# Projections in the ring of the score banks, one order for every step, and GpSimd's work moved: a transformer layer on one core

## The chip, the cores and the metric

The kernel runs on one core of a Trainium2 chip. The metric is the time of one execution on the device in microseconds (us); lower is better. Engines are named as in the profile: PE is TensorE (matmuls; PEld its weight loads), DVE is VectorE, ACT is ScalarE, POOL is GpSimd, and SP is SyncE, which issues the DMAs.

## What is computed

A layer with adaptive layer norm, in fp32, on x of shape (4, 1024, 256), with 16 heads of 16 columns. The second half is a recurrence over the four batches as time steps. Cut to what matters:

```python
mod = (silu(c) @ wmod).reshape(4, 6, 1, 256)
sa, ca, ga, sb, cb, gb = (mod[:, n] for n in range(6))
ga, gb = ((2 * (g >= 0) - 1) * maximum(abs(g), 0.25) for g in (ga, gb))
h = layernorm(x) * (1 + ca) + sa
Q, K, V = heads(h @ Wq.T + bq), heads(h @ Wk.T + bk), heads(h @ Wv.T + bv)
probs = softmax(Q @ K.T / 4) * where(arange(1024) == 0, 0.5, 1.0)
x = x + ga * ((probs @ V).merged() @ Wo.T + bo)
h = layernorm(x) * (1 + cb) + sb
for t in range(4):
    f = sigmoid(h[t] @ wf.T + c @ uf.T + bf)
    i = sigmoid(h[t] @ wi.T + c @ ui.T + bi)
    g = tanh(h[t] @ wc.T + c @ uc.T + bc)
    c = f * c + i * g
out = x + gb * tanh(h @ wo.T + c @ uo.T + bo)
```

## The kernel before

Each batch is a phase of 64 steps (`STEPS`): eight pairs of heads (`GROUPS`) by eight tiles of 128 keys (`KT`). Of the four phases the first prepares the second batch beside its attention (`qkv`), the two middle ones also finish the batch before (`post`), and the last only finishes. A prologue stands before them, a tail behind.

In a step TensorE makes four tiles of transposed scores (`exponents`, L459 to L469, into the banks `scoresT`), whose exponentials ScalarE writes to `probs` (L704). It also makes four tiles of scores of the head pair 13 steps on (`max_scores`, L434, L445, into the banks `scores`), whose row maxima VectorE takes (L823): they go into that pair's exponents later. Then it multiplies the probabilities of two steps before with the values (`weigh_values`, L487, into `acc`). The two heads of a pair stand on different rows of the array, so two neighbouring score tiles run side by side.

A step has at most one more piece, here called a projection (`fill`, L528), by the plan of the phase (`of_steps`, L121): at step 2 of each eight `norm` (the attention output transposed, L548, divided by VectorE, L932 to L936) and at step 4 `maxT` (the maxima transposed, L551; GpSimd splits them first, L1283 to L1289, at step 3). From step 3 on, in the middle phases: oT, wo, hT (14 to 17), qk and v (19 to 33), h2T (35 to 39), gates and pre (40 to 61). oT, hT and h2T are four transposes of 128 columns (L521); qk, v, wo, pre and a gate are products over 256 or, with the cell state, 512 rows (L502 to L504, L512 to L514), every one in three parts of high and low words. ScalarE reads out maxT, oT, hT, h2T, qk and the gates; VectorE reads out norm, v, wo and pre (`BY_ACT`, L92).

PSUM has eight banks: four `scoresT`, three `scores` and `acc`. The `scores` banks go round by tile number (L444, L445). A projection takes the next turn in the ring of the four `scoresT` banks (`turn_of_banks`, L149; `take_turn`, L448), between the transposed tiles; only in the last phase, once no more maxima are made (`maxima_run`, L228), do projections take `scores` banks (`late`). In the step behind a projection the order is therefore another:

```python
for n in range(4 if ph.in_a_row(i) else 2):
    exponents(ph, i, n)
...
    weigh_values(ph, i)
if not ph.in_a_row(i):
    for n in (2, 3):
        exponents(ph, i, n)
```

ScalarE's loop (`steps`, L768) follows that order. VectorE's (L1017) takes in each step the four maxima, then reads out the projection, then does its other work: the first norm's statistics (steps 4 to 7), moments (8, 9) and application (12 to 15), the same for the second norm (20 to 23, 24 and 25, 28 to 31), and the gates' products (`keep_cell`, `sum_gates`, L900, L911). `norm_moments` (L855) ends with the sum of variance and epsilon (L863), for which GpSimd waits before it takes the power (`inverse_deviation`, L1250).

GpSimd splits the transformed features into words (L1170), adds residuals (L1266), and in the first phase prepares what the later ones need: from step 36 on (`PREPARE_POST`), one item a step, it splits eight weights (L1180), starts the cell (L1209) and limits the eight rows of gates (`limit_gates`, L1216, five operations each). VectorE waits for the end of that before the second phase (L1118).

Of the kernel before, what the change touches and what calls it, by code (L numbers as in the profile page):

```python
# [21 lines left out]
ALU = mybir.AluOpType  # L22
# [51 lines left out]
PREPARE_POST = 36  # L74
# [20 lines left out]
class Phase:  # L95
# [8 lines left out]
    def __init__(self, b, base, split_base, qkv, post, plan=None):  # L104
# [10 lines left out]
        late = [(name, k) for i, name, k in self.plan if i is not None and not maxima_run(self, i)]  # L115
        self.late = late
# [32 lines left out]
    def turn_of_banks(self):  # L149

        if self.by_turns:
            return []
        at = {i: (name, k) for i, name, k in self.plan}
        ring = []
        for i in range(STEPS):
            ring += [4 * i + n for n in range(4)]
            if i in at and at[i] not in self.late:
                ring.append(at[i])
        assert all(isinstance(user, int) for user in ring[-TURNS:])
        return ring  # L160

    def in_a_row(self, i):

        return i - 1 not in self.at or self.at[i - 1] in self.late

    def turn(self, user):

        n = self.ring.index(user)
        return (n - len(self.ring)) % TURNS, self.ring[n - TURNS] if n >= TURNS else None
# [33 lines left out]
def phases():  # L203

    before = Phase(-1, (0, 0), 0, True, False, PROLOGUE)
    first = Phase(0, before.end(), 4, True, False)
    start, one = first.end(), Phase(1, (0, 0), 0, True, True)

# [4 lines left out]
    def mid(b):  # L213
        return Phase(b, *between(b), True, True)

    last = Phase(BATCH - 1, *between(BATCH - 1), False, True)
# [4 lines left out]
def freed(m, n):  # L221


    before = 4 * STEPS - 1
    return n - (BANKS if m >= BANKS else m + 1 + (before - m % BANKS) % BANKS) + 1


def maxima_run(ph, i):  # L228

    return ph.qkv or i < STEPS - LEAD  # L230
# [8 lines left out]
def adaln_layer(nc, x, w_all, cols_in, rows_in, cT, wmod_in, pieces, x1_spill, pre_spill, out):  # L239
    ctx = ExitStack()  # L240
    with ctx:
# [168 lines left out]
        def bank(ph, name, k):  # L410

            if ph.by_turns:
                return turns[ph.places[sum(ph.order[name, k])]]
            if (name, k) in ph.late:
                return scores[ph.late.index((name, k)) % BANKS]
            return scoresT[ph.turn((name, k))[0]]
# [14 lines left out]
        def _(pe):  # L431
            mm = nc.tensor.matmul

            def max_scores(ph, i, n):  # L434
# [9 lines left out]
                wait_past(pe, scores_used, freed(m, 4 * (STEPS * ph.b + LEAD) + m))  # L444
                mm(scores[m % BANKS][:, :], q_of(slot, h)[0:STACK, kt * P:(kt + 1) * P],  # L445
                   k_of(slot, h)[0:STACK, kh * HALF:(kh + 1) * HALF], start=True, stop=True).then_inc(scores_full, 1)

            def take_turn(ph, user):  # L448

                place, prior = ph.turn(user)  # L450
                if prior is None:
                    wait_past(pe, exp_done, 4 * STEPS * ph.b - TURNS + place + 1)
                elif isinstance(prior, int):
                    wait_past(pe, exp_done, 4 * STEPS * ph.b + prior + 1)
                else:
                    wait_read(ph, *prior)
                return scoresT[place]

            def exponents(ph, i, n):  # L459
# [8 lines left out]
                mm(take_turn(ph, 4 * i + n)[:, :], k_of(slot, h)[0:ROWS, kt * P:(kt + 1) * P],  # L468
# [59 lines left out]
            def fill(ph, name, k):  # L528
                n = [(a, c) for _, a, c in ph.plan].index((name, k))
                if (name, k) in ph.late:  # L530
                    turn = ph.late.index((name, k))
                    if turn < BANKS:

                        pe.wait_ge(scores_used, 4 * STEPS * BATCH)
                    else:
                        wait_read(ph, *ph.late[turn - BANKS])
                elif not ph.by_turns:
# [155 lines left out]
        def _(act):  # L693
            run = nc.scalar.activation

            def exponentials(ph, i, tiles):
# [3 lines left out]
                for n in tiles:  # L700
                    h, qh = T_ORDER[n]
                    m = 4 * i + n
                    act.wait_ge(scoresT_full, 4 * STEPS * ph.b + m + 1)
                    run(probs[:, step % (LAG + 1), h, qh * HALF:(qh + 1) * HALF], scoresT[ph.turn(m)[0]],  # L704
# [63 lines left out]
            def steps(ph, prior):  # L768
                for i in range(STEPS):
                    first_tiles = 4 if ph.in_a_row(i) else 2  # L770
                    exponentials(ph, i, range(first_tiles))
                    if i % KT == LAG - 1 and (prior or i >= KT):
                        evacuate_output(ph, i // KT)
                    exponentials(ph, i, range(first_tiles, 4))
# [39 lines left out]
        def _(dve):  # L814
            v = nc.vector

            def maximum(ph, i, n):
# [5 lines left out]
                v.tensor_reduce(max_half[:, hp % 2, col:col + 1], scores[m % BANKS][:, :], AX.X,  # L823
# [31 lines left out]
            def norm_moments(which, n, th):  # L855
# [301 lines left out]
        def _(pool):  # L1157
# [58 lines left out]
            def limit_gates(n, b):  # L1216

                if (n, b) == (0, 0):
                    pool.wait_ge(bias_in, 48)
                    pool.wait_ge(act_read, before.read("mod_rows", 3))  # L1220
                gate, sign, done = mod_rows[:, n, b, :], ga_bo[:, :], 5 * (BATCH * n + b)
# [6 lines left out]
                g.tensor_scalar(gate, gate, 0.25, 1.0, ALU.max, ALU.mult).then_inc(gate_rows, 1)  # L1228
                pool.wait_ge(gate_rows, done + 4)
                g.tensor_tensor(gate, gate, sign, ALU.mult).then_inc(gate_rows, 1)  # L1230
# [309 lines left out]
```

## Time and profile before

| | |
|---|---|
| median of 3 runs | 1070.92 us (1067.97 to 1077.85) |
| the profiled execution | 1076.62 us, its span 1074.8 us |
| busy share of the span | PE 94%, DVE 78%, ACT 61%, POOL 27% |
| mean granted TensorE clock | 0.965 of full speed |

The span runs from the first to the last instruction of the profiled execution; the time also holds what lies around it. Matmuls are pipelined and their ends are modelled, so a busy PE need not be at its peak: the steps are read by the start times of their instructions. The first phase begins at 85.55 us, the second at 295.11, the third at 525.29, the last at 772.11 (starts of the first transposed tile).

### The profile page before, as it was taken

The page shows a single profiled execution, that of the slowest core. Times are in us where ns is not written, and L with a number is a line of the kernel's source. Part 1 is how long each engine was busy: PE and PEld are TensorE (multiplying, and loading weights), DVE is VectorE, ACT ScalarE, POOL GpSimd, SP SyncE. Part 2 cuts the span into 40 slices and gives each one's busy share as a digit, 9 for nine tenths or more (in the row PEclk, how much of TensorE's full clock was granted, in tenths as well). Part 3 has the DMA queues.
Part 4 walks back from the last instruction along what each step waited for, and adds up shares of the span by engine and source line. Part 5 has one row for each costly group of instructions (what it writes and reads, how often), then busy time and mean ns, then how long its engine had stood idle before and what let it go on. Part 6 is the DMA issues. An engine that isn't in the chain of part 4 may idle for free.

```text
span 1074.8 us, 16565 instructions
## 1 busy us (share of the span) xinstructions
PE 1014.9 (94%) x5840; PEld 508.4 (47%) x5840; DVE 833.5 (78%) x1540; ACT 654.1 (61%) x1231; POOL 292.8 (27%) x398
## 2 busy tenths in 40 slices
PE   5999999997999999999999999999999999999893
PEld 4654344432344445454344454555444335554783
DVE  6478987886899888888899888676788997631578
ACT  3105777675775776767677767555676777566142
POOL 4110144368153441200444423010341112101600
PEclk9867999998999999999999999999999999999897
DMA  6823124121330241111412331021212110001504
GB/s 239 174 88 76 31 67 132 51 64 29 106 57 20 98 140 51 57 55 56 115 31 70 104 115 29 30 64 46 70 36 71 31 31 3 9 33 52 232 1 157
DMA packets 58146, 78.56 MB, mean 73 GB/s; under 512 B 20816, under 2 KB 39120, under 8 KB 57040
## 3 DMA queue, kind: packets, MB, share of 16 engines
q1 hardware_dynamic: 57872, 77.11, 24.3%
q8 instruction: 47, 0.77, 0.3%
q10 hardware_dynamic: 192, 0.39, 0.3%
q14 instruction: 35, 0.29, 0.1%
HBM read 44.97 MB, written 27.26 MB: 67 GB/s over the span
## 4 chain that ended last, share of the span: by engine, by line
PE 82%; DVE 10%; POOL 3%; DMA 2%; issue 2%; ACT 1%; ACTq 0%; SPq 0%; DVEq 0%; POOLq 0%
PE acc L487 22%; PE scoresT L468 17%; PE scores L445 16%; PE scoresT L502 5%; DVE max_half L823 5%; PE scoresT L503 4%; PE scoresT L504 4%; PE scoresT L512 2%; PE scoresT L521 2%; PE scoresT L514 2%; PE scoresT L513 2%; PE scoresT L548 1%; PE scores L502 1%; PE scores L504 1%; PE scores L503 1%
## 5 line engine op out<-in xcount | busy, mean ns | idle before, releaser
L823 DVE TENSOR_REDUCE max_half<-scores 128x1 f32<-128x512 f32 x1024 | 645.2, 683 | 149.1 <-PE scores L445 147.7
L704 ACT ACTIVATE probs<-scoresT 128x512 f32<-128x512 f32 x1024 | 545.7, 600 | 196.1 <-PE scoresT L468 195.0
L445 PE MATMUL scores<-stack 48*128 48x512 f32 x1024 | 292.2, 443 | 16.7 <-DVE max_half L823 13.4
L487 PE MATMUL acc<-probs,v_now 128*32 128x512 f32 x2048 | 274.2, 608 | 0.0
L468 PE MATMUL scoresT<-stack 51*128 51x512 f32 x1024 | 265.4, 480 | 2.1 <-ACT probs L704 1.6
L468 PEld LDWEIGHTS scoresT<-stack 51*128 51x128 f32 x1024 | 107.4, 186 | 220.8 <-ACT probs L704 183.6
L445 PEld LDWEIGHTS scores<-stack 48*128 48x128 f32 x1024 | 140.7, 191 | 126.9 <-DVE max_half L823 112.1
L1283 POOL TENSOR_SCALAR max_parts<-neg_max 128x16 bf16<-128x16 f32 x31 | 6.3, 204 | 279.8 <-DVE neg_max L832 279.7
L487 PEld LDWEIGHTS acc<-probs,v_now 128*32 128x32 f32 x2048 | 40.8, 108 | 79.3 <-issue 48.3
L502 PE MATMUL scoresT<-f_hi,w_hi 128*128 128x512 f32 x134 | 61.6, 459 | 4.5 <-DVE f_lo L894 4.5
L503 PE MATMUL scoresT<-f_lo,w_hi 128*128 128x512 f32 x134 | 55.3, 413 | 0.0
L504 PE MATMUL scoresT<-f_hi,w_lo 128*128 128x512 f32 x134 | 55.3, 413 | 0.0
L765 ACT ACTIVATE gates<-scoresT,cols 128x512 f32<-128x512 f32 x24 | 16.5, 688 | 55.3 <-PE scoresT L504 55.3
L512 PE MATMUL scoresT<-w_hi,f_hi 128*128 128x256 f32 x160 | 48.1, 300 | 0.0
L1177 POOL TENSOR_TENSOR f_lo<-whole,f_hi 128x512 fp32r<-128x512 f32 x36 | 46.0, 1279 | 3.0
L1166 POOL TENSOR_SCALAR parts<-whole 128x512 fp32r<-128x512 f32 x28 | 17.3, 617 | 105.4 <-ACT whole L746 97.5
L746 ACT ACTIVATE whole<-scoresT,cols 128x512 f32<-128x512 f32 x31 | 21.3, 688 | 39.3 <-PE scoresT L504 39.3
L513 PE MATMUL scoresT<-w_lo,f_hi 128*128 128x256 f32 x160 | 44.5, 278 | 0.0
L514 PE MATMUL scoresT<-w_hi,f_lo 128*128 128x256 f32 x160 | 44.4, 277 | 0.0
L1175 POOL TENSOR_SCALAR f_hi<-whole 128x512 fp32r<-128x512 f32 x36 | 22.2, 618 | 72.8 <-ACT whole L737 50.5
L502 PEld LDWEIGHTS scoresT<-f_hi,w_hi 128*128 128x128 f32 x134 | 26.3, 197 | 28.2 <-issue 19.9
L1168 POOL TENSOR_TENSOR parts<-whole,parts 128x512 fp32r<-128x512 f32 x28 | 35.9, 1281 | 2.3
(220 smaller groups left out, 980.3 us busy)
## 6 DMA issues: line engine op xcount, KB each, us to landing
stack<-halves SPq DMA_DIRECT2D x378, 64.0 KB, 2.9
halves<-parts SPq DMA_DIRECT2D x32, 512.0 KB, 2.8
x<-in_x SPq DMA_DIRECT2D x4, 1024.0 KB, 7.9
xn<-in_x SPq DMA_DIRECT2D x3, 1024.0 KB, 5.9
x_spill<-x SPq DMA_DIRECT2D x3, 1024.0 KB, 4.4
pre_spill<-attn SPq DMA_DIRECT2D x12, 256.0 KB, 2.0
stack<-pre_spill SPq DMA_DIRECT2D x3, 1024.0 KB, 7.4
probs<-x_spill SPq DMA_DIRECT2D x12, 256.0 KB, 9.8
```

The source lines that it names most:

```text
L445: mm(scores[m % BANKS][:, :], q_of(slot, h)[0:STACK, kt * P:(kt + 1) * P], k_of(slot, h)[0:STACK, kh * HALF:(kh + 1) * HALF], start=True, ...
L468: mm(take_turn(ph, 4 * i + n)[:, :], k_of(slot, h)[0:ROWS, kt * P:(kt + 1) * P], q_of(slot, h)[0:ROWS, qh * HALF:(qh + 1) * HALF], start=T ...
L487: one = mm(acc[j:j + 32, :], v_now[:, kt, head * VW:head * VW + 32], probs[:, step % (LAG + 1), h, qh * HALF:(qh + 1) * HALF], start=(kt = ...
L502: mm(dst, w1, hi[:, dt, :], start=begin, stop=False)
L503: mm(dst, w1, lo[:, dt, :], start=False, stop=False)
L504: one = mm(dst, w2, hi[:, dt, :], start=False, stop=end)
L512: mm(by_token(dst)[:, c, :], f_hi[:, dt, t], w_hi[:, u, dt, :], start=(dt == 0), stop=False)
L513: mm(by_token(dst)[:, c, :], f_hi[:, dt, t], w_lo[:, u, dt, :], start=False, stop=False)
L514: one = mm(by_token(dst)[:, c, :], f_lo[:, dt, t], w_hi[:, u, dt, :], start=False, stop=(dt == DT - 1))
L704: run(probs[:, step % (LAG + 1), h, qh * HALF:(qh + 1) * HALF], scoresT[ph.turn(m)[0]], ACT.Exp).then_inc(exp_done, 1)
L823: v.tensor_reduce(max_half[:, hp % 2, col:col + 1], scores[m % BANKS][:, :], AX.X, ALU.max).then_inc(scores_used, 1)
L1177: g.tensor_tensor(f_lo[:, dt, half], whole[:, k % 2, :], f_hi[:, dt, half].bitcast(F32), ALU.subtract).then_inc(split_features, 1)
```

## The change

Projections leave the `scoresT` banks, which then hold transposed tiles alone (tile number modulo four). They go into one ring with the score tiles, over the three `scores` banks, in the order in which TensorE makes them; the ring runs on from phase to phase (`turns_before`). In every step TensorE makes four transposed tiles, a pair of score tiles, the values, a pair of score tiles and the projection, and ScalarE takes four exponentials in a row. On GpSimd the preparing work of the first phase begins at step 2 instead of 36 with the weights and the cell's start; the gates' rows are limited from step 40 on, each in two halves (three operations, then two). The sum of variance and epsilon goes from VectorE to GpSimd.

```diff
-PREPARE_POST = 36
+SPLIT_WEIGHTS = 2
+LIMIT_GATES = 40
...
     def turn_of_banks(self):
...
-        for i in range(STEPS):
-            ring += [4 * i + n for n in range(4)]
-            if i in at and at[i] not in self.late:
+        for i in range(STEPS - LEAD if self.b < 0 else 0, STEPS if self.b < BATCH else 0):
+            if maxima_run(self, i):
+                ring += [4 * i + n for n in range(4)]
+            if i in at:
                 ring.append(at[i])
...
+    def place_in_ring(self, user):
+        return (self.turns_before + self.ring.index(user)) % BANKS
...
             def max_scores(ph, i, n):
...
-                wait_past(pe, scores_used, freed(m, 4 * (STEPS * ph.b + LEAD) + m))
-                mm(scores[m % BANKS][:, :], q_of(slot, h)[0:STACK, kt * P:(kt + 1) * P],
+                mm(take_turn(ph, m)[:, :], q_of(slot, h)[0:STACK, kt * P:(kt + 1) * P],
...
             def take_turn(ph, user):
...
+                n = ph.ring.index(user)
+                if n < BANKS:
+                    wait_past(pe, scores_used, ph.tiles_before(ph.ring[0]) - BANKS + n + 1)
+                elif isinstance(ph.ring[n - BANKS], int):
+                    pe.wait_ge(scores_used, ph.tiles_before(ph.ring[n - BANKS]) + 1)
                 else:
-                    wait_read(ph, *prior)
-                return scoresT[place]
+                    wait_read(ph, *ph.ring[n - BANKS])
+                return scores[ph.place_in_ring(user)]
...
-                mm(take_turn(ph, 4 * i + n)[:, :], k_of(slot, h)[0:ROWS, kt * P:(kt + 1) * P],
+                m = 4 * i + n
+                wait_past(pe, exp_done, 4 * STEPS * ph.b + m - TURNS + 1)
+                mm(scoresT[m % TURNS][:, :], k_of(slot, h)[0:ROWS, kt * P:(kt + 1) * P],
...
                 for i in range(STEPS):
-                    for n in range(4 if ph.in_a_row(i) else 2):
+                    for n in range(4):
                         exponents(ph, i, n)
...
-                    if not ph.in_a_row(i):
-                        for n in (2, 3):
-                            exponents(ph, i, n)
...
             def norm_moments(which, n, th):
...
-                dve.wait_ge(mean_ready[which], 2 * n + th + 1)
-                v.tensor_scalar(var_eps[:, which, 4 * th:4 * th + 4], mean_var[:, which, 4 * th:4 * th + 4, 1], EPS,
-                                None, ALU.add).then_inc(var_ready[which], 1)
...
-            def limit_gates(n, b):
+            def limit_gates(n, b, half):
...
-            def prepare_post(n):
-                weights = UC + 1 - WO
+            def prepare_post(i):
+                n, weights = i - SPLIT_WEIGHTS, UC + 1 - WO
...
-                if n < weights:
+                if 0 <= n < weights:
                     split_weight(1 if WO + n < WX else 2, WO + n)
                 elif n == weights:
                     start_cell()
-                elif n <= weights + 2 * BATCH:
-                    limit_gates(*divmod(n - weights - 1, BATCH))
+                n = i - LIMIT_GATES
+                if 0 <= n < 4 * BATCH:
+                    limit_gates(n // (2 * BATCH), n // 2 % BATCH, n % 2)
...
             def inverse_deviation(which, n, th):
+                pool.wait_ge(mean_ready[which], 2 * n + th + 1)
+                four = slice(4 * th, 4 * th + 4)
+                g.tensor_scalar(var_eps[:, which, four], mean_var[:, which, four, 1], EPS, 1.0, ALU.add,
+                                ALU.mult).then_inc(var_ready[which], 1)
                 pool.wait_ge(var_ready[which], 2 * n + th + 1)
...
-                    if not ph.post and i >= PREPARE_POST:
-                        prepare_post(i - PREPARE_POST)
+                    if not ph.post:
+                        prepare_post(i)
```

On TensorE, in the second phase, step 38, between the h2T projections of steps 37 and 38 (the third phase reads alike), there stood before, with the numbers of the banks and the semaphores waited for (`ident,xn` are the transposes, `acc` the values):

```order
L521 MATMUL scoresT3<-ident,xn 128x128 x3
L468 MATMUL scoresT0<-stack 128x512 [waits exp_done]
L468 MATMUL scoresT1<-stack 128x512 [waits exp_done]
L445 MATMUL scores2<-stack 128x512 [waits scores_used]
L445 MATMUL scores0<-stack 128x512 [waits scores_used]
L487 MATMUL acc<-probs,v_now 32x512 x3
L468 MATMUL scoresT2<-stack 128x512 [waits exp_done]
L468 MATMUL scoresT3<-stack 128x512 [waits act_read]
L445 MATMUL scores1<-stack 128x512 [waits scores_used]
L445 MATMUL scores2<-stack 128x512 [waits scores_used]
L521 MATMUL scoresT0<-ident,xn 128x128 [waits ln_done1,exp_done]
```

The same place now, where line 459 makes transposed tiles, 433 score tiles, 478 values and 512 transposes:

```order
L512 MATMUL scores1<-ident,xn 128x128 x3
L459 MATMUL scoresT0<-stack 128x512 [waits exp_done]
L459 MATMUL scoresT1<-stack 128x512 [waits exp_done]
L459 MATMUL scoresT2<-stack 128x512 [waits exp_done]
L459 MATMUL scoresT3<-stack 128x512 [waits exp_done]
L433 MATMUL scores2<-stack 128x512 [waits scores_used]
L433 MATMUL scores0<-stack 128x512 [waits scores_used]
L478 MATMUL acc<-probs,v_now 32x512 x3
L433 MATMUL scores1<-stack 128x512 [waits act_read]
L433 MATMUL scores2<-stack 128x512 [waits scores_used]
L512 MATMUL scores0<-ident,xn 128x128 [waits ln_done1,scores_used]
```

Two transposed tiles moved ahead of the first score pair, and the projection now stands in a `scores` bank: the third score tile waits for its read-out (`act_read`), and the projection for a maximum (`scores_used`).

On GpSimd, in the first phase, the split of the maxima at step 51 (its first operation is the one from `neg_max`) stood before behind the last rows of gates that are limited ahead of it:

```order
L1222 TENSOR_SCALAR ga_bo<-mod_rows 128x256 [waits gate_rows]
L1224 TENSOR_SCALAR ga_bo<-ga_bo 128x256 [waits gate_rows]
L1226 TENSOR_TENSOR mod_rows<-mod_rows,ga_bo 128x256 [waits gate_rows]
L1228 TENSOR_SCALAR mod_rows<-mod_rows 128x256 [waits gate_rows]
L1230 TENSOR_TENSOR mod_rows<-mod_rows,ga_bo 128x256 [waits gate_rows]
L1283 TENSOR_SCALAR max_parts<-neg_max 128x2x8 [waits max_loaded,max_seq,gate_rows]
```

Now it stands behind the first half of a row, and the second half follows it:

```order
L1205 TENSOR_SCALAR ga_bo<-mod_rows 128x256 [waits gate_rows]
L1207 TENSOR_SCALAR ga_bo<-ga_bo 128x256 [waits gate_rows]
L1209 TENSOR_TENSOR mod_rows<-mod_rows,ga_bo 128x256 [waits gate_rows]
L1264 TENSOR_SCALAR max_parts<-neg_max 128x2x8 [waits max_loaded,max_seq,gate_rows]
L1266 TENSOR_TENSOR max_rest<-neg_max,max_parts 128x16 [waits max_seq]
L1268 TENSOR_SCALAR max_parts<-max_rest 128x2x8 [waits max_seq]
L1270 TENSOR_TENSOR max_parts<-max_rest,max_parts 128x2x8 [waits max_seq]
L1195 TENSOR_SCALAR mod_rows<-mod_rows 128x256
```

The weights and the cell's start, which stood ahead of all this in steps 36 to 44, now stand in steps 2 to 10.

## Rows read from the trace of the kernel before

**Rows 1.** Busy time by stretch; columns in its first line.

```profile
core 0: us, PE busy (x) PEld busy (x) DVE busy (x) ACT busy (x) POOL busy (x), PEclk, DMA share, GB/s
128.50:201.60 73.10, 72.97 (x446) 34.31 (x445) 58.41 (x101) 52.91 (x99) 24.48 (x32) 1.00 0.30 91
201.60:252.70 51.10, 50.00 (x302) 19.14 (x301) 46.04 (x83) 37.84 (x74) 35.40 (x47) 1.00 0.18 49
252.70:266.40 13.70, 7.57 (x35) 2.76 (x36) 5.62 (x9) 4.50 (x10) 12.20 (x19) 0.76 0.01 2
295.10:525.30 230.20, 226.01 (x1379) 105.47 (x1376) 196.86 (x365) 160.49 (x304) 61.35 (x87) 1.00 0.24 68
525.30:574.10 48.80, 46.95 (x299) 22.42 (x299) 45.32 (x90) 32.75 (x64) 24.60 (x29) 1.00 0.24 58
574.10:648.40 74.30, 73.63 (x445) 34.90 (x444) 64.07 (x125) 52.13 (x97) 27.77 (x35) 1.00 0.34 104
648.40:772.10 123.70, 122.09 (x709) 61.90 (x708) 87.89 (x151) 75.71 (x143) 16.11 (x28) 1.00 0.16 47
772.10:945.90 173.80, 171.28 (x1029) 78.13 (x1029) 146.19 (x268) 119.25 (x231) 41.31 (x57) 1.00 0.12 34
```

**Rows 2.** Timeline, first batch, steps 39 and 40: start us, length us, instruction [idle before].

```profile
218.36 0.50 PE L445 MATMUL scores<-stack 48*128 48x512 f32 x2
218.70 0.64 PE L468 MATMUL scoresT<-stack 51*128 51x512 f32 x4
218.90 2.48 DVE L823 TENSOR_REDUCE max_half<-scores 128x1 f32<-128x512 f32 x4 [0.22 <-PE scores L445]
219.18 0.96 PE L445 MATMUL scores<-stack 48*128 48x512 f32 x2
219.64 0.18 PEld L445 LDWEIGHTS scores<-stack 48*128 48x128 f32 x1 [0.51 <-DVE max_half L823]
220.07 1.07 PE L487 MATMUL acc<-probs,v_now 128*32 128x512 f32 x8
221.06 0.50 PE L445 MATMUL scores<-stack 48*128 48x512 f32 x2
```

**Rows 3.** Timeline of TensorE, third batch, step 38 and the start of 39.

```profile
660.38 0.51 PE L468 MATMUL scoresT<-stack 51*128 51x512 f32 x2
...
662.74 0.66 PE L521 MATMUL scoresT<-ident,xn 128*128 128x128 f32 x4
663.32 0.50 PE L468 MATMUL scoresT<-stack 51*128 51x512 f32 x2
```

**Rows 4.** Timeline of TensorE, third batch: the projection of step 22, then step 23.

```profile
604.47 0.50 PE L502 MATMUL scoresT<-f_hi,w_hi 128*128 128x512 f32 x1
...
606.06 0.50 PE L468 MATMUL scoresT<-stack 51*128 51x512 f32 x2
```

**Rows 5.** Timeline, first batch: starts of steps 44 and 46, step 52's projection.

```profile
229.75 0.48 PE L468 MATMUL scoresT<-stack 51*128 51x512 f32 x1
...
235.84 0.40 PE L468 MATMUL scoresT<-stack 51*128 51x512 f32 x2
...
260.12 0.72 POOL L1230 TENSOR_TENSOR mod_rows<-mod_rows,ga_bo 128x256 f32<-128x256 f32 x1
...
262.18 0.27 PE L551 MATMUL scoresT<-ident_bf,max_parts 128*48 128x128 bf16 x1 [6.13 <-POOL max_parts L1289]
```

**Rows 6.** The epsilon sum (min/median/max ns), and GpSimd beside one of 1.06.

```profile
L863 DVE TENSOR_SCALAR var_eps<-mean_var x16: 170/171/1067, 7.2 to 1019.1; 128x4 f32<-128x4 f32 x16
...
555.12 1.28 POOL L1270 TENSOR_TENSOR x<-attn,x 128x512 f32<-128x512 f32 x1 [2.07 <-DVE attn L963]
```

**Rows 7.** Groups by line and shape: count, busy us, mean ns, idle before.

```profile
L869 DVE TENSOR_SCALAR xn<-xn,mean_var,rstd 128x256 f32<-128x256 f32 x32 | 15.5, 533 | 0.0
L869 DVE TENSOR_SCALAR xn<-x,mean_var,rstd 128x256 f32<-128x256 f32 x32 | 11.8, 414 | 2.3 <-POOL rstd L1253 2.3
L916 DVE SCALAR_TENSOR_TENSOR gates<-gates 128x512 f32<-128x512 f32 x16 | 11.0, 686 | 23.6 <-ACT gates L765 23.6
```

More of the change, by code:

```diff
@@ L113, in __init__ @@
         self.places = [self.place(n) for n in range(len(self.plan))] if self.by_turns else []
-        late = [(name, k) for i, name, k in self.plan if i is not None and not maxima_run(self, i)]
-        self.late = late
+        self.turns_before = turns_before
         self.ring = self.turn_of_banks()
@@ L149, in turn_of_banks, with tiles_before @@
     def turn_of_banks(self):
-        if self.by_turns:
-            return []
-        at = {i: (name, k) for i, name, k in self.plan}
+        at = {i: (name, k) for i, name, k in self.plan if i is not None}
         ring = []
-        for i in range(STEPS):
-            ring += [4 * i + n for n in range(4)]
-            if i in at and at[i] not in self.late:
+        for i in range(STEPS - LEAD if self.b < 0 else 0, STEPS if self.b < BATCH else 0):
+            if maxima_run(self, i):
+                ring += [4 * i + n for n in range(4)]
+            if i in at:
                 ring.append(at[i])
-        assert all(isinstance(user, int) for user in ring[-TURNS:])
+        assert not self.qkv or all(isinstance(user, int) for user in ring[-BANKS:])
         return ring
[L162 to L169, printed above, removed]
+    def place_in_ring(self, user):
+        return (self.turns_before + self.ring.index(user)) % BANKS
+    def tiles_before(self, m):
+        return 4 * (STEPS * self.b + LEAD) + m
     def full(self, name, k):
@@ L205, in phases @@
     before = Phase(-1, (0, 0), 0, True, False, PROLOGUE)
-    first = Phase(0, before.end(), 4, True, False)
+    first = Phase(0, before.end(), 4, True, False, turns_before=len(before.ring))
     start, one = first.end(), Phase(1, (0, 0), 0, True, True)
+    turns = len(before.ring) + len(first.ring)
     def between(b):
@@ L213, in mid @@
     def mid(b):
-        return Phase(b, *between(b), True, True)
-    last = Phase(BATCH - 1, *between(BATCH - 1), False, True)
+        return Phase(b, *between(b), True, True, turns_before=turns + (b - 1) * len(one.ring))
+    last = Phase(BATCH - 1, *between(BATCH - 1), False, True, turns_before=turns + (BATCH - 2) * len(one.ring))
     after = Phase(BATCH, last.end(), last.split_base + len(last.features), False, True, TAIL)
     return before, first, mid, last, after
-def freed(m, n):
-    before = 4 * STEPS - 1
-    return n - (BANKS if m >= BANKS else m + 1 + (before - m % BANKS) % BANKS) + 1
 def maxima_run(ph, i):
@@ L413, in bank @@
                 return turns[ph.places[sum(ph.order[name, k])]]
-            if (name, k) in ph.late:
-                return scores[ph.late.index((name, k)) % BANKS]
-            return scoresT[ph.turn((name, k))[0]]
+            return scores[ph.place_in_ring((name, k))]
         def qk_before(ph, name):
@@ L529, in fill @@
                 n = [(a, c) for _, a, c in ph.plan].index((name, k))
[L530 to L537, printed above, removed]
+                if not ph.by_turns:
                     take_turn(ph, (name, k))
@@ L694, in _, with exponentials @@
             run = nc.scalar.activation
-            def exponentials(ph, i, tiles):
+            def exponentials(ph, i):
                 step = STEPS * ph.b + i
                 wait_past(act, pv_done, step - LAG)
-                for n in tiles:
-                    h, qh = T_ORDER[n]
+                for n, (h, qh) in enumerate(T_ORDER):
                     m = 4 * i + n
                     act.wait_ge(scoresT_full, 4 * STEPS * ph.b + m + 1)
-                    run(probs[:, step % (LAG + 1), h, qh * HALF:(qh + 1) * HALF], scoresT[ph.turn(m)[0]],
+                    run(probs[:, step % (LAG + 1), h, qh * HALF:(qh + 1) * HALF], scoresT[m % TURNS],
                         ACT.Exp).then_inc(exp_done, 1)
```

30 lines of the change are left out of this document (12 added, 18 removed).

## The prediction

> **What bounds the kernel now.** I read the table of stretches first [rows 1]. TensorE is busy nearly all the time, except from 252.7 to 266.4 us, where it has 7.57 us of 13.70 and a granted clock of 0.76; VectorE is full in steps 0 to 13 of a middle batch (45.3 of 48.8 us) and far from full in steps 34 to 63 (87.9 of 123.7). But a busy TensorE can still be waiting inside a modelled matmul, so the steps have to be taken apart by the timeline. I name the matmuls of a step e (four transposed score tiles, for ScalarE's exponentials), s0 to s3 (score tiles, for VectorE's maxima), v (values) and F (the projection, where there is one).
>
> A step without F [rows 2] lasts 2.70 us (218.36 to 221.06, from one s2 to the next) and is a loop of latencies. s2 starts at 218.36; VectorE begins on it 0.54 later and needs 0.68; four reductions in a row take 2.48, so they start 0.60 apart. TensorE goes on 0.05 after the end (218.90 + 0.69, then 219.64), because with three banks the next step's s1 waits for this s2. v follows 0.43 later, and the next s2 0.99 after that. 0.54 + 0.68 + 0.05 + 0.43 + 1.00 = 2.70.
>
> A step among other steps with F shows TensorE's own pace [rows 3]: 660.38 to 662.74 for e, s and v, then 0.58 for four transposes; the next begins at 663.32, 2.94 later. A large F takes 1.59 [rows 4]. With the cell state a gate takes 1.38 more: the third batch's 246.8 us (48.8 + 74.3 + 123.7) less the second's 230.2, over 12 gates [rows 1].
>
> **The change, part by part.**
>
> *GpSimd's late work.* The maxT of step 52 in the first batch waits 6.13 us for GpSimd, which is still limiting gates at 260.12 [rows 5]. Steps 52 and 53 take 13.70 us [rows 1]; steps 44 and 45, with the same work, take 6.09 (229.75 to 235.84). The difference, clock included, is 7.6 us. After the change eight weights are split from step 2 on and the gates limited from step 40, in halves. GpSimd had 24.5 of 73.1 us of work and then 35.4 of 51.1 [rows 1], so there is room, and the whole loss goes: **-7.6**. What is late next is the ring, below.
>
> *The epsilon sum leaves VectorE.* It takes 0.17 us, but up to 1.07, next to GpSimd's residual add, which takes 1.28 [rows 6]; the long ones stand in steps 8 and 9 of the two middle batches. Four times 0.9 goes off VectorE there; it is inside the figures for steps 0 to 13 below. GpSimd waits there for VectorE already, and 0.2 more for it hides in that wait.
> The Trainium skill (SBUF — State Buffer, "Who interferes with whom") says that such an instruction and one of GpSimd shut each other out for a whole instruction; 1067 against 170 ns agree. By that rule, weight splits beside the apply steps 12 to 15 would cost VectorE up to 8 x 0.9 = 7 us; the moved splits and the cell's start end with step 10, so here the sum is the same by rule and by row.
>
> *F in the ring of three banks.* TensorE's own time does not change: first pair 0.34, a pair behind another 0.24, s to v 0.33, v 1.00, a lone pair 0.43 [rows 2], together 2.34 + F, against the 2.36 + F of the old order. What changes is who waits for whom. With s0 s1 s2 s3 F in three banks, the next s0 needs s2, the next s1 needs s3 (before: s2), s2 needs F read out, s3 needs s0, and the next F needs s1. Behind a waiting s1 stand v and all the rest of TensorE's queue, and behind v ScalarE's exponentials two steps on.
>
> (a) After a short F the loop has one reduction more: 2.70 + 0.60 = 3.30 a step, whatever F is, up to 0.58. As delays against 2.34 + F: 0.38 behind four transposes or a norm, 0.76 behind a maxT (0.2; 0.27 at the lower clock in rows 5), and 0.45 behind a step without F (2.25 of its own), as now. The trace has no such step; the bounds are 0, if the projections hide the wait as they do now, and 0.60, one whole reduction. I take 0.38, which the loop gives.
> (b) A large F leaves time for s2 and s3. But it needs s1: 0.58 to s0, 0.44 to VectorE's start (0.54 less the 0.10 by which a pair behind another is quicker), 0.60 + 0.68 + 0.05, which is 2.35 after the last F, against 2.34: no delay, and no margin.
> (c) Where VectorE reads F out itself (512 columns, as the gate operations of 0.69 [rows 7]) and has other work B before the next maximum, the slack is 0.3 and the delay B - 0.3: 0.1 at wo 0 and wo 1; 1.4 at wo 3 (two applies; their mean of 533 ns against 414 shows stretched ones); 0.8 and 0.5 at v 0 and v 1; 1.1 at pre 0 (two gate operations). Behind a short F: 0.7 at the maxT behind gate 2, 0.6 at the norm behind gate 9, 0.1 at each norm; 1.1 at the batch's seam, as now. That is about 7.8 in a middle batch.
>
> The third batch by its stretches [rows 1]:
> - Steps 0 to 13 (2 bare, 2 norm, 4 oT, 2 maxT, 4 wo): 2 x 2.25 + 6 x 2.92 + 2 x 2.54 + 4 x 3.93 = 42.8; delays 3 x 0.45 + 6 x 0.38 + 2 x 0.76 = 5.2; VectorE 1.3: 49.3, now 48.8.
> - Steps 14 to 33 (4 hT, 2 norm, 2 maxT, 8 qk, 4 v): 6 x 2.92 + 2 x 2.54 + 12 x 3.93 = 69.8; delays 6 x 0.38 + 2 x 0.76 = 3.8; VectorE 3.2: 76.8, now 74.3.
> - Steps 34 to 63 (4 norm, 4 h2T, 4 maxT, 12 gates, 4 pre, 2 bare): 8 x 2.92 + 4 x 2.54 + 12 x 5.31 + 4 x 3.93 + 2 x 2.25 = 117.5; delays 8 x 0.38 + 4 x 0.76 + 0.45 = 6.5; VectorE 3.4: 127.4, now 123.7.
>
> That is **+6.5** for the third batch, and the same for the second, whose gates are shorter on both sides. In the last batch up to step 50 (now 173.8) the ten steps behind a transposition group's members and its norm cost 0.4 more each, and the pairs of norm and maxT beside large projections some 0.3 each: **+5**. In the first batch, steps 14 to 33 are as in the third with less of VectorE's work: 75.4, now 73.1, **+2.3**. Its steps 34 to 51 stand mostly alone: 18 x 2.70 + 5 x 0.60 + 0.3 = 51.9, now 51.1; with a little back at its early maxT, **+0.6**.
>
> Taking four e in a row costs ScalarE nothing: it has 52.1 of 74.3 us in steps 14 to 33 [rows 1]. SyncE's DMAs keep their steps.
>
> Sum: -7.6 + 2.3 + 0.6 + 6.5 + 6.5 + 5 = +13.3; I take **+13**, 1.2%. The profiled execution took 1076.62 us (span 1074.8), 0.5% above the median of 1070.92; 1089.6 on its scale is 1084 on the median's.
>
> **The rivals.**
>
> *The delays and VectorE's work overlap* (within 1%). Where VectorE is late, TensorE has s2 and s3 written long before, and s1 then waits for VectorE's work alone and not for the ring as well. If two thirds of the 7.8 in each middle batch vanish so, 10 us go: 1074. For it: VectorE is full in steps 0 to 13. Against it: in steps 34 to 63, with 12 of a batch's 28 short projections, it is idle for 36 us.
>
> *GpSimd's part decides* (faster). If s3 is reduced whenever s1 is due, what is left is -7.6 and four times 0.9, 11 us together: 1060. The place is s1 behind a short F; there are 96 of these, so the 24 us that I charge are 0.25 each above what they wait now, and below 0.11 each the kernel is faster. Against it stands the loop of rows 2, in which s1 waits for s2 already.
>
> *Large projections pay too* (slower still). By (b) they have no margin; a reduction that starts 0.1 later than I work out delays each of 88: +9, 1093.
> The Trainium skill (Perfetto Trace Analysis, "Optimization Strategy") takes one gap that repeats on the engine that should be full as a possible sign of too few buffers. Five users on three banks would by that rule show a gap in every step with F; by the rows only behind short ones.
>
> **How the numbers follow.** About 1% is what a measurement of this kernel can tell from no change. The forecast, 1084 with its own range of 1075 to 1093, has 0.55 (0.45 above 1081.6, 0.10 within 1%); the overlap has 0.27; GpSimd's part 0.08 (0.07 faster, 0.01 within); large projections 0.10. So slower 0.55, within 1% 0.38, faster 0.07. For the range, the upper bound of (a), 0.22 more at some 66 steps, would be +14, and the lower is the second rival; with 2 in 10 left out I take 1064 to 1096.
>
> **What would show it.** Right: no wait of TensorE for GpSimd near the first batch's end and a granted clock of 1.00 there; h2T steps of 3.30 with the second s tile waiting for VectorE; qk steps still at 3.92; bare ones at 2.70; the middle batches 6 us longer each. Wrong: h2T steps still at 2.94 (the ring costs nothing), qk steps above 4.0 (no margin), or a new wait for GpSimd in steps 2 to 12 of the first batch.

## The result, and the profile of the changed kernel

The changed kernel took 1079.9 us (median of 22 runs, 1075.37 to 1090.82), the kernel before 1074.16 us (22 runs) beside it: a ratio of 1.0057, 95% interval 1.0032 to 1.0083. It is 0.6% slower, 6 us, where 13 us (1.2%) were forecast; that is within the 1% which the prediction calls no change, though the interval lies above 1. Two of the twelve runs of the kernel with GpSimd's work moved alone (2004.75 and 2065.78 us) and one of the six with the three edits (1174.87) are slow ones, which no ratio below contains, and the one profile of the former is of its 2004.75 us.

The profiled execution took 1080.08 us (span 1078.2). Its stretches are those of [rows 1] but for the third line, which holds steps 52 to 54 and not 52 and 53; stretches are cut where the first transposed tile of a step starts:

```profile
core 0: us, PE busy (x) PEld busy (x) DVE busy (x) ACT busy (x) POOL busy (x), PEclk, DMA share, GB/s
122.45:197.05 74.60, 74.03 (x446) 35.61 (x442) 58.19 (x101) 50.10 (x97) 24.54 (x32) 1.00 0.30 89
197.05:248.26 51.21, 50.13 (x304) 19.74 (x304) 46.48 (x83) 38.72 (x76) 24.53 (x40) 1.00 0.18 49
248.26:256.96 8.70, 8.46 (x51) 3.18 (x49) 7.70 (x13) 6.48 (x14) 7.94 (x11) 1.00 0.01 3
282.49:518.50 236.01, 232.22 (x1379) 108.69 (x1375) 196.01 (x361) 156.19 (x304) 62.27 (x91) 0.99 0.24 67
518.50:569.06 50.56, 50.24 (x299) 23.41 (x299) 44.13 (x88) 32.43 (x64) 25.00 (x31) 0.93 0.24 55
569.06:644.98 75.92, 74.50 (x443) 35.97 (x442) 63.86 (x123) 50.12 (x97) 28.33 (x37) 1.00 0.33 102
644.98:772.35 127.37, 125.47 (x709) 63.95 (x708) 88.65 (x151) 73.63 (x143) 16.11 (x28) 1.00 0.16 46
772.35:949.94 177.59, 175.28 (x1027) 80.15 (x1027) 146.88 (x266) 118.28 (x231) 41.72 (x59) 1.00 0.12 33
```

Steps 52 and 53 of the first batch now take 6.00 us for 13.70. Steps 34 to 63 of the third batch take 127.37 us for 123.7, steps 14 to 33 take 75.92 for 74.3, and the last batch up to step 50 takes 177.59 for 173.8. The 0.99 and 0.93 come from short stretches at the lower clock, which the next profile does not have there; for the middle batches the profile of the changed kernel with GpSimd's work at its old place (below) is the cleaner one:

```profile
294.02:528.82 234.80, 230.99 (x1379) 108.41 (x1375) 196.12 (x361) 156.10 (x304) 62.29 (x91) 1.00 0.23 67
528.82:577.07 48.25, 47.78 (x299) 22.33 (x299) 44.02 (x88) 32.37 (x64) 24.96 (x31) 1.00 0.23 58
577.07:652.96 75.89, 74.51 (x444) 35.93 (x443) 63.86 (x123) 50.12 (x97) 28.32 (x37) 1.00 0.32 102
652.96:780.34 127.38, 125.47 (x710) 63.93 (x709) 88.65 (x151) 73.62 (x143) 16.13 (x28) 1.00 0.16 46
```

So the second batch is 4.6 us longer than before, and the third 4.7 (251.52 for 246.82).

The step that the forecast rests on, h2T at step 38 of the third batch, in the timeline (answers to [rows 3]):

```profile
657.33 1.29 DVE L801 TENSOR_REDUCE max_half<-scores 128x1 f32<-128x512 f32 x2 [0.74 <-PE scores L433]
...
657.81 0.73 PE L459 MATMUL scoresT<-stack 51*128 51x512 f32 x4
...
658.38 0.78 PE L433 MATMUL scores<-stack 48*128 48x512 f32 x2
...
658.67 0.18 PEld L433 LDWEIGHTS scores<-stack 48*128 48x128 f32 x1 [0.34 <-DVE max_half L801]
...
659.09 1.07 PE L478 MATMUL acc<-probs,v_now 128*32 128x512 f32 x8
...
661.10 0.73 PE L459 MATMUL scoresT<-stack 51*128 51x512 f32 x4
```

From 657.81 to 661.10 are 3.29 us, where the same step took 2.94. VectorE's two reductions, of s2 and s3 of the step ahead, end at 658.62; the weights of the second score tile load at 658.67, 0.05 later, and the values follow at 659.09. The waits of all such loads together grew from the first of these lines (the kernel before) to the second (after); total us, times, longest:

```profile
PEld scores L445 <- DVE max_half L823: 112.1, 187, 1.7
```

```profile
PEld scores L433 <- DVE max_half L801: 145.4, 290, 1.7
```

A large projection, step 23 of the third batch (answers to [rows 4]), still leaves 1.59 us behind its first matmul, and the step takes 605.79 - 601.87 = 3.92:

```profile
601.87 0.73 PE L459 MATMUL scoresT<-stack 51*128 51x512 f32 x4
...
604.20 0.50 PE L493 MATMUL scores<-f_hi,w_hi 128*128 128x512 f32 x1
...
605.79 0.73 PE L459 MATMUL scoresT<-stack 51*128 51x512 f32 x4
```

And step 52 of the first batch (answers to [rows 5]): GpSimd begins to split the maxima 3.7 us ahead, and the maxT waits for it no more:

```profile
247.37 0.20 POOL L1264 TENSOR_SCALAR max_parts<-neg_max 128x16 bf16<-128x16 f32 x1 [4.11 <-issue]
...
251.06 0.24 PE L535 MATMUL scores<-ident_bf,max_parts 128*48 128x128 bf16 x1
```

### The profile page after: what moved, and what is told of

Read it like the earlier page. It is cut to its first block, busy times and chain, and to the rows that moved or that the text cites. A ratio compares the mean times of both kernels' runs of the same rounds, so it can differ in the third digit from the quotient of the medians.

```text
span 1078.2 us, 16380 instructions
## 1 busy us (share of the span) xinstructions
PE 1024.8 (95%) x5840; PEld 515.3 (48%) x5840; DVE 831.6 (77%) x1524; ACT 641.8 (60%) x1231; POOL 296.6 (28%) x414
## 4 chain that ended last, share of the span: by engine, by line
PE 74%; DVE 22%; issue 2%; DMA 1%; ACT 0%; SPq 0%; DVEq 0%
PE acc L478 19%; PE scores L433 17%; DVE max_half L801 16%; PE scoresT L459 9%; PE scores L493 5%; PE scores L495 4%; PE scores L494 4%; PE scores L503 3%; PE scores L512 2%; PE scores L505 2%; PE scores L504 2%; PE scoresT L493 1%; PE scoresT L495 1%; PE scoresT L494 1%; DVE xn L844 1%
## 5 line engine op out<-in xcount | busy, mean ns | idle before, releaser
L433 PE MATMUL scores<-stack 48*128 48x512 f32 x1024 | 326.6, 481 | 15.3 <-DVE max_half L801 8.6
L459 PE MATMUL scoresT<-stack 51*128 51x512 f32 x1024 | 194.6, 442 | 0.0
L493 PE MATMUL scores<-f_hi,w_hi 128*128 128x512 f32 x130 | 57.6, 443 | 1.0
L495 PE MATMUL scores<-f_hi,w_lo 128*128 128x512 f32 x130 | 51.3, 395 | 0.0
L494 PE MATMUL scores<-f_lo,w_hi 128*128 128x512 f32 x130 | 51.0, 393 | 0.0
L503 PE MATMUL scores<-w_hi,f_hi 128*128 128x256 f32 x164 | 49.5, 302 | 1.0
L504 PE MATMUL scores<-w_lo,f_hi 128*128 128x256 f32 x164 | 45.6, 278 | 0.0
L505 PE MATMUL scores<-w_hi,f_lo 128*128 128x256 f32 x164 | 45.6, 278 | 0.0
L717 ACT ACTIVATE whole<-scores,modT 128x512 f32<-128x512 f32 x29 | 22.5, 781 | 34.6 <-PE scores L512 32.3
L503 PEld LDWEIGHTS scores<-w_hi,f_hi 128*128 128x128 f32 x164 | 30.7, 187 | 12.2 <-DVE max_half L801 10.3
```

What stands on the lines that cost most here:

```text
L433: mm(take_turn(ph, m)[:, :], q_of(slot, h)[0:STACK, kt * P:(kt + 1) * P], k_of(slot, h)[0:STACK, kh * HALF:(kh + 1) * HALF], start=True, s ...
L459: mm(scoresT[m % TURNS][:, :], k_of(slot, h)[0:ROWS, kt * P:(kt + 1) * P], q_of(slot, h)[0:ROWS, qh * HALF:(qh + 1) * HALF], start=True, s ...
L493: mm(dst, w1, hi[:, dt, :], start=begin, stop=False)
L494: mm(dst, w1, lo[:, dt, :], start=False, stop=False)
L495: one = mm(dst, w2, hi[:, dt, :], start=False, stop=end)
L503: mm(by_token(dst)[:, c, :], f_hi[:, dt, t], w_hi[:, u, dt, :], start=(dt == 0), stop=False)
```

## The experiments

**Half of one reduction.** The cause that was forecast is that behind a short projection s1 waits for the reduction of s3, the fourth of a step. If so, a shorter fourth reduction shortens those steps of the changed kernel by as much, and not those of the kernel before. VectorE reduces 256 of the fourth tile's 512 columns, in both kernels:

```diff
-                v.tensor_reduce(max_half[:, hp % 2, col:col + 1], scores[ph.place_in_ring(m)][:, :], AX.X,
+                v.tensor_reduce(max_half[:, hp % 2, col:col + 1], scores[ph.place_in_ring(m)][:, 0:HALF // 2 if n == 3 else HALF], AX.X,
```

The changed kernel so:

> The changed kernel with a shorter maximum of the fourth score tile: VectorE reduces 256 of its 512 columns, and the other half is left out of the maxima. Theory (the second tile of the next step waits for the fourth one's reduction): that reduction gets some 0.27 us shorter, so steps of h2T in a row go from 3.30 to about 3.03, steps behind a maxT lose 0.27 too, and steps without a projection (39 to 41 of the first phase) stay at 2.70, since their loop runs over the third tile. About 20 to 25 us less than the changed kernel. Rival (the order of four transposed tiles in a row sets 3.30): h2T steps stay at 3.30.

The kernel before so:

> The kernel before with the same shorter maximum of the fourth score tile (256 of its 512 columns; the other half is left out). Theory: h2T steps stay at 2.94, since there no tile's write waits for the fourth one's reduction, qk steps at 3.92 and bare steps at 2.70; only the steps where VectorE is full (norm's statistics, moments, applications) gain, 5 to 10 us in all. Rival (VectorE's load sets the pace everywhere): h2T and bare steps shorten as well.

They took 1048.7 and 1055.83 us (one run each; the kernel before 1076.88 on that chip). In the changed kernel the h2T step is now 640.29 - 637.26 = 3.03 us, 0.27 less, and s1 no longer waits:

```profile
636.78 1.02 DVE L801 TENSOR_REDUCE max_half<-scores 128x1 f32<-128x512 f32 x2 [0.46 <-PE scores L433]
...
637.26 0.73 PE L459 MATMUL scoresT<-stack 51*128 51x512 f32 x4
...
637.83 0.52 PE L433 MATMUL scores<-stack 48*128 48x512 f32 x2
...
638.29 1.07 PE L478 MATMUL acc<-probs,v_now 128*32 128x512 f32 x8
...
640.29 0.73 PE L459 MATMUL scoresT<-stack 51*128 51x512 f32 x4
```

The two reductions take 1.02 for 1.29, which is the 0.27. The kernel before keeps its 2.93 there, and both keep 2.70 in a step without F: the fourth reduction sets the pace of the changed kernel's h2T step, and neither that of the old h2T step nor that of a step without F. Summed over the batches (steps 1 and on, to step 50 of the last), the edit takes 9.2 us off the 36 steps behind four transposes in the changed kernel and 3.0 in the one before, nothing in either off the 54 behind a qk or a gate. The first miss is the total of the changed kernel, 31 us under its median where 20 to 25 were expected: besides the 9.2, 7.3 go behind its 29 norms and 8.2 behind its 30 maxT. The second is the total of the kernel before, 21 us against its chip's one run and 14.3 in its batches, where 5 to 10 were expected: 5.9 us of it stand behind its 29 norms. There VectorE divides and takes the negative maxima before it comes to the next score tiles, and s3 waits for the reduction of s0, as at step 27 of the third batch:

```profile
622.12 0.18 DVE L832 TENSOR_REDUCE neg_max<-max_half 128x16 f32<-128x32 f32 x1
622.22 2.47 DVE L823 TENSOR_REDUCE max_half<-scores 128x1 f32<-128x512 f32 x4
...
622.95 0.18 PEld L445 LDWEIGHTS scores<-stack 48*128 48x128 f32 x1 [0.25 <-DVE max_half L823]
```

A shorter reduction ahead lets VectorE begin earlier there. The kernel before was bound by reductions in more places than the step without F.

**One part alone, and one part undone.** GpSimd's preparing work moved, in the kernel before:

```diff
-PREPARE_POST = 36
+SPLIT_WEIGHTS = 2
+LIMIT_GATES = 40
...
```

> The kernel before with one part of the change: GpSimd's preparing work of the first phase at steps 2 to 10 and 40 to 55. Theory (the ring costs, GpSimd's part gains): the 7.4 us of steps 52 to 54 go and nothing else changes, so 0.7% faster than before; step 52 at 2.5 and step 53 at about 4.0 or both as steps 44 and 45 are, with no wait for GpSimd and a granted clock of 1.00 there. Rival (the new place disturbs VectorE or holds maxT in steps 2 to 12): some of it comes back in the first phase, 0.3% or less.

It took 1066.94 us (median of twelve; 1073.04 for the kernel before; ratio 0.9926, 0.9898 to 0.9955): 7.9 us by the ratio. Its steps are read from the kernel of the three edits, below, which has the same work at the same place. The reverse, the changed kernel with that work where it was:

> The changed kernel with GpSimd's preparing work back at step 36 and the gates limited whole. Theory: the stall at step 52 of the first phase comes back, 7.4 us, so 1.3% slower than before. Rival (the ring's steps leave GpSimd the time it lacked): not over 0.8% slower than before.

It took 1089.66 us (ratio 1.0163, 1.0108 to 1.0217), and the old wait is there again:

```profile
260.05 0.27 PE L534 MATMUL scores<-ident_bf,max_parts 128*48 128x128 bf16 x1 [6.38 <-POOL max_parts L1266]
```

The epsilon sum on GpSimd, in the kernel before:

```diff
-                v.tensor_scalar(var_eps[:, which, 4 * th:4 * th + 4], mean_var[:, which, 4 * th:4 * th + 4, 1], EPS,
-                                None, ALU.add).then_inc(var_ready[which], 1)
...
+                g.tensor_scalar(var_eps[:, which, four], mean_var[:, which, four, 1], EPS, 1.0, ALU.add,
+                                ALU.mult).then_inc(var_ready[which], 1)
```

> The kernel before with the sum of variance and epsilon on GpSimd. Theory: steps 9 and 10 of the two middle phases go from 4.83 and 3.85 us to 3.95 and 2.95, 3.6 us in all, 0.3% faster. Rival (the residual add on GpSimd delays the power, and the norm's application in steps 12 to 15 waits): those steps gain, but steps 12 to 16 lose as much.

It took 1069.73 us (ratio 0.9981, 0.9952 to 1.0010), which by itself settles nothing. By steps it does: 9 and 10 of each middle batch go from 4.84 and 3.85 to 3.91 and 2.92, step 10 of the first and step 26 of the last from 3.8 to 3.4; by batches 4.5 us go. GpSimd's own sum is short everywhere (in that kernel's trace, min/median/max ns; the VectorE one of [rows 6] went up to 1067):

```profile
L1250 POOL TENSOR_SCALAR var_eps<-mean_var x16: 192/193/402, 7.5 to 1010.6; 128x4 f32<-128x4 f32 x16
```

**A part that the prediction missed: the seam.** Before, the score banks begin anew with each batch, at `m % BANKS`. A batch has 256 tiles, one more than a multiple of three, so its last tile and the next batch's first stand in one bank. The ring of the changed kernel runs on. This alone, in the kernel before:

```diff
-                wait_past(pe, scores_used, freed(m, 4 * (STEPS * ph.b + LEAD) + m))
-                mm(scores[m % BANKS][:, :], q_of(slot, h)[0:STACK, kt * P:(kt + 1) * P],
+                tile = 4 * (STEPS * ph.b + LEAD) + m
+                wait_past(pe, scores_used, tile - BANKS + 1)
+                mm(scores[tile % BANKS][:, :], q_of(slot, h)[0:STACK, kt * P:(kt + 1) * P],
...
```

> The kernel before with the three score banks taken in turn across the phases' seams. Theory: step 0 of the second, third and last phase goes from 3.3 to 3.45 us to 2.7 to 2.85, 1.9 us in all, 0.2%; nothing else changes. Rival (step 0 waits for the gates' sums on VectorE, as the prediction had it): step 0 stays where it was.

One run took 1071.93 us. Step 0 falls from 3.31 to 2.71 in the second batch, from 3.45 to 2.84 and from 3.46 to 2.85 in the two after it, from 3.37 to 2.86 in the first: 2.3 us. In the kernel before, the first score pair of step 0 in the second batch waits nearly a microsecond; with banks that run on, the pair starts 0.47 behind the step's first transposed tile:

```profile
295.11 0.63 PE L468 MATMUL scoresT<-stack 51*128 51x512 f32 x4
...
296.65 0.50 PE L445 MATMUL scores<-stack 48*128 48x512 f32 x2 [0.91 <-DVE max_half L823]
```

```profile
293.69 0.63 PE L469 MATMUL scoresT<-stack 51*128 51x512 f32 x4
...
294.16 0.97 PE L446 MATMUL scores<-stack 48*128 48x512 f32 x2
```

**All but the ring and the order.** The kernel before with these three edits together, so that the changed kernel differs from it by the ring and the order of a step alone:

> The kernel before with everything of the change but the ring and the order of the tiles: GpSimd's work moved, the epsilon sum on GpSimd, and the three score banks taken in turn across the phases' seams. Theory: -7.4 for GpSimd, -3.5 for the epsilon sum (four times 0.9), -1.9 for the seams (step 0 of the second, third and last phase at 2.7 to 2.85 instead of 3.3 to 3.45), so 12 to 13 us or 1.2% faster than before, and 18 to 19 us faster than the changed kernel, which is what ring and order cost. Rival (ring and order cost nothing, and what the change lost it lost elsewhere): within 0.3% of the changed kernel.

It took 1061.75 us (ratio 0.9874, 0.9835 to 0.9913), which beats both kernels. Ring and order cost 1.0057/0.9874, 1.9%, 20 us (15 to 25 by the two intervals together, an estimate). By batches that is 1.3 in the first (steps 52 to 55 from the changed kernel itself), 6.9 and 7.1 in the middle, and 4.8 in the last over steps 0 to 49 (174.58 for 169.74): 20.1.

**The order alone.** The same kernel with four transposed tiles in a row in every step, projections still among the `scoresT` banks:

```diff
-        return i - 1 not in self.at or self.at[i - 1] in self.late
+        return True
```

> The kernel before with GpSimd's work moved, the epsilon sum on GpSimd, the seams as in the change, and the new order of tiles, but projections still in the ring of the transposed tiles. Theory: the order alone is bad with that ring, since the fourth transposed tile of the step behind a projection waits for its read-out, 0.5 us or more at each of some 150 projections: over 60 us slower than before. Rival (the order is what costs, whatever the ring): as slow as the changed kernel, 0.5% over before.

One run took 1151.93 us, and steps with a large projection 4.57. In step 23 of the third batch three transposed tiles start at 642.81, and the fourth at 643.70, when ScalarE has read out the projection whose turn it takes:

```profile
642.81 0.73 PE L470 MATMUL scoresT<-stack 51*128 51x512 f32 x3
642.96 0.69 ACT L748 ACTIVATE whole<-scoresT,cols 128x512 f32<-128x512 f32 x1 [1.93 <-issue]
...
643.70 0.18 PEld L470 LDWEIGHTS scoresT<-stack 51*128 51x128 f32 x1 [0.60 <-ACT whole L748]
...
647.38 0.73 PE L470 MATMUL scoresT<-stack 51*128 51x512 f32 x3
```

So four transposed tiles in a row, with projections among them, cost 90 us over the kernel of the three edits (1151.93 for 1061.75): this order needs the ring. The ring with the old order was not run, so the 20 us are the price of the two together.

**One bank more for the ring.** If a fifth user of three banks is the cost, four banks end it. The changed kernel with `scoresT` of three banks and the freed one in the ring from the first batch on, and two transposed tiles ahead of each score pair:

```diff
+        self.banks = BANKS if b < 0 else BANKS + 1
...
-        return (self.turns_before + self.ring.index(user)) % BANKS
+        return (self.turns_before + self.ring.index(user)) % self.banks
...
-                wait_past(pe, exp_done, 4 * STEPS * ph.b + m - TURNS + 1)
-                mm(scoresT[m % TURNS][:, :], k_of(slot, h)[0:ROWS, kt * P:(kt + 1) * P],
+                wait_past(pe, exp_done, m - (TURNS - 1) + 1)
+                mm(scoresT[m % (TURNS - 1)][:, :], k_of(slot, h)[0:ROWS, kt * P:(kt + 1) * P],
...
-                    for n in range(4):
+                    for n in (0, 1):
                         exponents(ph, i, n)
...
```

> The changed kernel with one bank moved from the transposed tiles (three left) to the ring of score tiles and projections (four), and two transposed tiles again ahead of each score pair. If the cost of the ring is that a fifth user of three banks makes the second score tile wait for the last maximum of the step before, it goes: with four banks that tile needs the third score tile again behind a projection (h2T steps 2.95 to 3.05 instead of 3.30), and without one it needs the last tile but four, so that a step without a projection is bounded by VectorE's four maxima alone (2.48 instead of 2.70); steps with a large projection stay at 3.92. The whole is then 1035 to 1050 us. Rival: three banks are too few for ScalarE's exponentials, TensorE waits for them in each step, steps without a projection take 2.7 to 2.9, large ones over 4.1, and the whole is 1070 us or more.

It took 1060.37 us (1073.93 for the kernel before; ratio 0.9855, 0.9786 to 0.9924), as fast as the kernel of the three edits within their intervals, but not the 1035 to 1050 expected. The h2T step is back at 2.94 and the qk steps are at 3.92, as the theory has it. The rest is a miss. A step without F takes 2.84, more than the 2.48 expected and more than the 2.70 of both kernels: there the rival is right, since the second transposed tile waits for an exponential. And two hT steps take 4.34. Steps 40 of the first batch and 15 of the third:

```profile
218.38 0.39 PE L461 MATMUL scoresT<-stack 51*128 51x512 f32 x1
...
218.99 0.50 PE L461 MATMUL scoresT<-stack 51*128 51x512 f32 x1 [0.23 <-ACT probs L688]
...
221.23 0.40 PE L461 MATMUL scoresT<-stack 51*128 51x512 f32 x1
```

```profile
569.45 2.03 DVE L848 TENSOR_SCALAR xn<-xn,mean_var,rstd 128x256 f32<-128x256 f32 x2
570.05 1.28 POOL L1156 TENSOR_TENSOR f_lo<-whole,f_hi 128x512 fp32r<-128x512 f32 x1
...
572.13 0.66 PE L514 MATMUL scoresT<-ident,xn 128*128 128x128 f32 x4 [0.98 <-DVE max_half L805]
```

The last three lines show two applies of 1.02 us each beside GpSimd's words (the mean of such an apply in [rows 7] is 0.533): the bank is there, and VectorE is late. Against the kernel of the three edits this costs some 7 us behind the 12 hT. The Trainium skill (SBUF — State Buffer, "Who interferes with whom") lets such a pair of instructions exclude each other; the 1.02 agrees.

The same four and three banks with four transposed tiles in a row:

> The same four and three banks, but four transposed tiles in a row as in the changed kernel. The fourth then waits for the exponential of the first of its own step, 0.6 us of ScalarE's time behind its start, with the score tiles and all else queued behind it: each step about 0.6 longer than with two and two, steps with a large projection 4.3 to 4.5, the whole 1100 to 1170 us. If the order of the transposed tiles does not matter, it is as fast as with two and two.

One run took 1242.94 us, with 5.00 to 5.01 for a large step: slower than the 4.3 to 4.5 and the 1100 to 1170 us expected, in the expected direction. Step 23 of the third batch shows why:

```profile
697.22 0.73 PE L461 MATMUL scoresT<-stack 51*128 51x512 f32 x3
697.33 0.69 ACT L728 ACTIVATE whole<-scores,cols 128x512 f32<-128x512 f32 x1 [2.36 <-PE scores L497]
697.91 2.05 ACT L686 ACTIVATE probs<-scoresT 128x512 f32<-128x512 f32 x4
...
698.55 0.50 PE L461 MATMUL scoresT<-stack 51*128 51x512 f32 x1 [0.61 <-ACT probs L686]
```

The fourth tile ends at 699.05, 1.83 behind the start of the first, where in the changed kernel all four take 0.73. That is 1.1 more, the whole way from 3.92 to 5.00; the 0.6 expected left out that the first exponential itself begins 0.69 behind its tile.

## Why the prediction was half right

The direction held and the size did not. The time lies within 1%, the first rival's side, though not by that rival's way. Its terms, with what the experiments make of each (us; steps 0 to 63, in the last batch 0 to 49):

| term | predicted | measured |
|---|---|---|
| GpSimd's late work | -7.6 | -7.5 |
| epsilon sum (inside the figures for steps 0 to 13) | -3.6 | -4.5 |
| seam | 0 | -2.3 |
| ring and order | +24.5 | +20.1 |
| sum | +13.3 | +5.8 |

The ring's 24.5 is the rest of the forecast's sum (its second rival calls it 24). The last column is worked out from the batches: the first goes from 209.57 to 201.09 with the three edits, of which seam and epsilon take 0.5 each; the middle ones lose 1.8 each by the epsilon sum. 5.8 is 0.54%, beside 0.57% of the runs.

- **The loop (a)** held: bare steps 2.70, h2T and oT 3.30 behind each other, the wait where it was said to be, and its cause shown by the half reduction and, together with the old order, by the fourth bank. So did 0.76 behind a maxT (the qk step 21 of the third batch, 4.71 for 3.93), of which the kernel before already paid most (4.54). Against the kernel of the three edits, the ring costs 8.4 us behind the 36 groups of four transposes, 5.6 behind 29 norms and 8.4 behind 30 maxT; 3.2 stand behind all the large ones, and steps behind none give back 5.4.
- **Large projections (b)** held, and with them fell the third rival: steps 22 to 25 take 3.92 to 3.95, 0.02 more on average.
- **VectorE's own read-outs (c)** were about right one by one and too large in sum: 7.8 in a middle batch, where the third shows 6.4. Half of that is addition: the terms that the prediction lists come to 7.1. (Its stretches likewise come to 6.7 for the third batch, where it writes 6.5.) The step behind wo 3 pays 1.3, behind v 0 and v 1 0.7 and 0.4, behind pre 0 1.0, the maxT behind gate 2 and the norm behind gate 9 0.7 each, seven norms 0.7 in all, step 63 0.9, and wo 0 and wo 1 nothing. Another 0.5 went where a delay of one step spared the next: hT steps 15 to 17 take 3.05, 3.58 and 3.05, and the maxT behind an oT or h2T 2.76, not 2.92.
- **The seam** was the step that failed outright: 1.1 "as now". The diff says that the ring runs on, and I charged the wait without asking which two tiles share a bank; 2.3 us.
- **Lone short projections** of the first batch cost less than 0.60 each: steps 34 to 51 take 51.21, not 51.9, as the step behind a norm alone takes 2.62 and each maxT gives back 0.45 at its own step and at the second one behind (2.96 for 3.41, 2.70 for 3.15). Steps 14 to 33 take 74.60, not 75.4.
- **GpSimd's work** went as forecast, wait, clock and all; nothing new waits for it in steps 2 to 12. Steps 0 to 13 of the first batch are longer in the changed kernel's profile, 44.34 us for 43.00, but at a mean granted clock of 0.82 for 0.88 (step 3 takes 4.16 for 2.70, at 0.50); with the three edits, the same work of GpSimd among them, they take 41.92.

The first rival had two thirds of (c) vanish in the two middle batches, 10 us; 2.8 are missing, half of them never there. Of the 7.5 us between forecast and result the seam holds 2.3, the epsilon sum 0.9, the ring in the middle batches 2.6 (8.3 each forecast, 7.0 measured) and in the first 1.6 (2.9 and 1.3).

The Trainium skill (Perfetto Trace Analysis, "Optimization Strategy") takes one gap that repeats as a possible sign of too few buffers. Behind short projections the trace agrees: one bank more, with the old order, takes h2T from 3.30 to 2.94. Elsewhere the bank moves the gap, 2.70 to 2.84 behind ScalarE.

## What to carry to other kernels

Count the users of a ring of banks per turn, and which read-out each one waits for: one more user can put the last reduction of a step into the loop, and it costs what the step is too short to cover of it: here 0.36 of 0.60 us at each h2T step. When a change holds several edits, look for the one that undoes a wait nobody named (here where two phases meet) as well as for the one that makes a new one. Time such edits apart: here the three small ones are 1.3% faster alone, and the ring hid them.

## What was not expected of the hardware

TensorE's clock fell while it was fully busy. In the changed kernel's profile it is 0.55 and 0.52 (the lower level, 1.2 GHz) for 7.3 us at the start of the third batch, where TensorE had worked 14.29 of the 15 us ahead at 1.00:

```profile
505.00:520.00 15.00, 14.29 (x80) 6.03 (x78) 11.33 (x19) 10.28 (x21) 2.09 (x3) 1.00 0.36 114
520.00:524.00 4.00, 4.00 (x21) 1.71 (x24) 2.90 (x6) 2.38 (x6) 2.57 (x2) 0.55 1.12 231
524.00:527.30 3.30, 3.30 (x15) 1.25 (x15) 1.71 (x4) 1.79 (x5) 3.22 (x4) 0.52 0.59 91
527.30:540.00 12.70, 12.54 (x77) 5.20 (x76) 11.52 (x23) 9.00 (x19) 5.00 (x8) 1.00 0.08 14
```

The kernel before has 1.00 there [rows 1]; with the epsilon sum on GpSimd it falls to 0.50 at the same place, from 521.0 to 527.8. What made it fall was not tried. And the first batch begins at 78.1 to 88.0 us in the eleven profiles used here, though the work ahead of it is the same but for its banks: a single profile's total says little of a change of 6 us, and a table of steps says it well.
